# Attention factor from eight strided 32-row products and one eviction, and a longer way for a tile of gates in the ordering table

### What is the reference?

```python
def _mamba(...):                       # per direction, 256 inner channels, 16 states
    def step(h, inp):
        dt_l, B_l, C_l, u_l = inp
        dA = jnp.exp(dt_l[:, :, None] * A)
        h = dA * h + (dt_l * u_l)[:, :, None] * B_l[:, None, :]
        y = jnp.einsum('bds,bs->bd', h, C_l)
        return (h, y)

def _L1_attn_ref(x, W1, b1, w2, b2):   # x: (32, 1408, 128), 16 heads
    f = jnp.einsum('bih,ha->bia', x, W1[:h])
    g = jnp.einsum('bjh,ha->bja', x, W1[h:])
    t = jnp.tanh(f[:, :, None, :] + g[:, None, :, :] + b1)
    scores = jnp.einsum('bija,a->bij', t, w2[:, 0]) + b2[0]
    e = jnp.exp(scores) * flag         # strictly lower triangle
    w = e / (jnp.sum(e, axis=-1, keepdims=True) + 1e-10)
    return jnp.einsum('bij,bjh->bih', w, x)

def _L1_ffn_ref(x, router_w, router_b, expert_w, expert_b):   # 8 experts, top 2
    top_p, top_i = jax.lax.top_k(softmax(x @ router_w + router_b), 2)
    top_p = top_p / jnp.sum(top_p, axis=-1, keepdims=True)
    expert_out = jnp.einsum('bnd,edc->bnec', x, expert_w) + expert_b
    return jnp.einsum('bnk,bnkc->bnc', top_p, take(expert_out, top_i))
```

### Which lines change?

The weights of `f` are no longer repeated 8 times. `w1f` holds them in two forms of 32 columns, one with the 16 heads in the left half and one in the right half, and zeros elsewhere. The product `fr` becomes eight products of 32 rows: each reads every eighth token of the block (64 columns, stride 8), and two of them, left and right, add up in one quarter of the partitions. What lands in PSUM is already the 128 x 64 factor, and one VectorE instruction adds the bias and evicts it. The buffer `FT`, which lay in `OB`, goes, and so does the semaphore `fc_ev`. In the table the job `fc` goes from 1.4 to 0.3.

The table also gets a made-up engine `way` with no instructions: a job `gw` of 3.0 between the gate copy `gl` and the product `gx`. It can shift `gx`, and with it what follows, in the fixed orders.

```diff
@@ -75,7 +75,8 @@
         lnw = sb("lnw", [P, P])
         lnb_ = sb("lnb", [ROW1 + 1, P])
         cen = sb("cen", [P, DIRS * H2])
-        w1r = sb("w1r", [P, 2, IB, HEADS])
+        w1r = sb("w1r", [P, IB, HEADS])
+        w1f = sb("w1f", [P, 2, 2 * HEADS])
         b1c = sb("b1c", [P, 1])
         w2c = sb("w2c", [P, 1])
         b2c = sb("b2c", [P, 1])
@@ -132,7 +133,7 @@
         gsm = sb("gsm", [P, 4])
         rc = sb("rc", [P, 2])
 
-        FT, XHT, OUT = OB, YN, X3
+        XHT, OUT = YN, X3
         cb, ones, lnb = w_dt[ROW1:ROW1 + 1, :, :], CP[ROW1:ROW1 + 1, :], lnb_[ROW1:ROW1 + 1, :]
         CMP, CMQ = (PR[:, :, :].rearrange("p a n -> p (a n)")[:, i * PW:i * PW + MAXT * EXPERTS * EXPERTS]
                     .rearrange("p (t e) -> p t e", e=EXPERTS) for i in range(2))
@@ -233,7 +234,7 @@
             def _(pool):
                 n = 0
                 for t, value in ((ident, 0.0), (gavg, 0.25), (mask8, 1.0), (above, 1.0),
-                                 (earlier, 1.0), (w2b, 0.0), (zero, 0.0), (mhalf, -0.5), (sel, 0.0), (w_dt, 0.0), 
+                                 (earlier, 1.0), (w2b, 0.0), (zero, 0.0), (w1f, 0.0), (mhalf, -0.5), (sel, 0.0), (w_dt, 0.0), 
                                  (CP, 1.0)):
                     pool.memset(t[...], value).then_inc(s_pool0, 1)
                     n += 1
@@ -298,8 +299,9 @@
                         for lo, hi, f in ((0, RANK, 0.5), (RANK, RANK + STATE, 0.25), (RANK + STATE, CPN, 0.5)):
                             did(dve.tensor_scalar(w_cp[:, d, k, lo:hi], w_xp[:, d, k, lo:hi], f, None, ALU.mult))
                         did(dve.tensor_scalar(diag[:, d, k, :], ident[:, :], dD[:, d, k:k + 1], 0.5, ALU.mult, ALU.mult))
-                for g in range(2):
-                    did(dve.tensor_copy(w1r[:, g, :, :], w1[:, g, :].unsqueeze(1).broadcast_to([P, IB, HEADS])))
+                did(dve.tensor_copy(w1r[:, :, :], w1[:, 0, :].unsqueeze(1).broadcast_to([P, IB, HEADS])))
+                for par in range(2):
+                    did(dve.tensor_copy(w1f[:, par, HEADS * par:HEADS * (par + 1)], w1[:, 1, :]))
                 for r in range(4):
                     did(dve.tensor_scalar(w2b[:, r, IB * r:IB * r + IB], mask8[:, :], w2c[:, 0:1], None, ALU.mult))
                 dve.wait_ge(s_act0, 1)
@@ -324,7 +326,7 @@
         def arrange(jobs):
 
 
-            lag = {"pe": 0.2, "dve": 0.15, "act": 0.2, "pool": 0.15, "sp": 2.0}
+            lag = {"pe": 0.2, "dve": 0.15, "act": 0.2, "pool": 0.15, "sp": 2.0, "way": 0.0}
             need = {k: len(set(j[3])) for k, j in jobs.items()}
             after = defaultdict(list)
             for k, j in jobs.items():
@@ -382,7 +384,7 @@
                     busy[e] = False
                     put(events, (now + lag[e], next(tick), 1, e, k))
                     for f in after[k]:
-                        if jobs[f][0] == e and e != "sp":
+                        if jobs[f][0] == e and e not in ("sp", "way"):
                             need[f] -= 1
                             if need[f] == 0:
                                 put(ready[e], (jobs[f][2], next(tick), f))
@@ -390,7 +392,7 @@
                     if k in holder:
                         free_banks.append(holder[k])
                     for f in after[k]:
-                        if jobs[f][0] != e or e == "sp":
+                        if jobs[f][0] != e or e in ("sp", "way"):
                             need[f] -= 1
                             if need[f] == 0:
                                 put(ready[jobs[f][0]], (jobs[f][2], next(tick), f))
@@ -587,7 +589,7 @@
                     add(("xht", i), "pe", 0.28 * nt, at + 6.5 + late, ("xh", i), frees=("xhtc", i))
                     add(("xhtc", i), "act", 0.6, at + 7 + late, ("xht", i))
                     add(("fr", i), "pe", 0.95, at + 7.5 + late, ("xhtc", i), items_of(s - 1) and ("th", items_of(s - 1) - 1) or None, frees=("fc", i))
-                    add(("fc", i), "dve", 1.4, at + 8 + late, ("fr", i))
+                    add(("fc", i), "dve", 0.3, at + 8 + late, ("fr", i))
                     add(("gr", i), "pe", 0.95, at + 8 + late, ("xhtc", i), ("fr", i), items_of(s - 1) and ("th", items_of(s - 1) - 1) or None, frees=("grc", i))
                     add(("grc", i), "act", 0.6, at + 8.5 + late, ("gr", i))
 
@@ -652,7 +654,8 @@
                     add(("gs", m), "sp", 1.0, at + 5.5, ("ptc", m))
                     for k in range(nt):
                         add(("gl", m, k), "sp", 2.5, at + 6 + 3.5 * k, ("gs", m), k and ("out", m, k - 1) or None, k and ("gl", m, k - 1) or None)
-                        add(("gx", m, k), "pool", 2.4, at + 7 + 3.5 * k, ("gl", m, k), ("x3c", m))
+                        add(("gw", m, k), "way", 3.0, at + 6.5 + 3.5 * k, ("gl", m, k))
+                        add(("gx", m, k), "pool", 2.4, at + 7 + 3.5 * k, ("gw", m, k), ("x3c", m))
                         add(("out", m, k), "pe", 2.8, at + 8 + 3.5 * k, ("gx", m, k), frees=("outc", m, k))
                         add(("outc", m, k), "act", 0.25, at + 8.5 + 3.5 * k, ("out", m, k))
                     add(("so", m), "sp", 0.8, at + 8.5 + 3.5 * nt, ("outc", m, nt - 1))
@@ -679,7 +682,7 @@
                 if what in ("gn2", "gn3"):
                     return gn_ev, 2 * key[1] + int(what[2]) - 1
                 one = {"aexp": exp_done, "scale": t2_done, "oc": o_ev, "xhtc": xht_ev,
-                       "fc": fc_ev, "grc": gr_ev, "x3c": x3t_ev, "lgv": lg_ev, "ptc": pt_ev}[what]
+                       "fc": fc_ready, "grc": gr_ev, "x3c": x3t_ev, "lgv": lg_ev, "ptc": pt_ev}[what]
                 return one, key[1] + 1
 
             with nc.Block() as block:
@@ -1126,8 +1129,17 @@
                             a, L = cols(tails[i])
                             A = claim(key)
                             pe.wait_ge(xht_ev, i + 1)
-                            pe.matmul(ps[:, A, 0:L], w1r[:, int(what == "fr"), :, :].rearrange("p i a -> p (i a)"), XHT[:, 0:L],
-                                      start=True, stop=True).then_inc(fr_ps if what == "fr" else gr_ps, 1)
+                            if what == "gr":
+                                pe.matmul(ps[:, A, 0:L], w1r[:, :, :].rearrange("p i a -> p (i a)"), XHT[:, 0:L],
+                                          start=True, stop=True).then_inc(gr_ps, 1)
+                            else:
+                                of = XHT[:, 0:L].rearrange("p (b i) -> p i b", i=IB)
+                                for par in range(2):
+                                    for q in range(4):
+                                        last = pe.matmul(ps[32 * q:32 * q + 32, A, 0:L // IB], w1f[:, par, :], of[:, 2 * q + par, :],
+                                                         start=(par == 0), stop=(par == 1), skip_group_check=True)
+                                        if par == 1:
+                                            last.then_inc(fr_ps, 1)
                         if what == "x3t":
                             m = key[1]
                             A = claim(key)
@@ -1288,16 +1300,11 @@
                         if what == "fc":
                             i = key[1]
                             a, L = cols(tails[i])
-                            dve.wait_ge(fr_ps, i + 1)
+                            dve.wait_ge(fr_ps, 4 * (i + 1))
                             if items_of(tail_s[i] - 1):
                                 dve.wait_ge(th_att, items_of(tail_s[i] - 1))
-                            ft = FT[:, 0:L].rearrange("p (b i) -> p b i", i=IB)
-                            dve.tensor_tensor(ft, ps[:, bank_of[("fr", i)], 0:L].rearrange("p (b i) -> p b i", i=IB),
-                                              mask8[:, :].unsqueeze(1).broadcast_to([P, L // IB, IB]), ALU.mult).then_inc(fc_ev, 1)
-                            dve.wait_ge(fc_ev, i + 1)
-                            f = FC[:, a // IB:(a + L) // IB]
-                            link(dve.tensor_reduce(f, ft, AX.X, ALU.add))
-                            dve.tensor_scalar(f, f, b1c[:, 0:1], None, ALU.add).then_inc(fc_ready, 1)
+                            dve.tensor_scalar(FC[:, a // IB:(a + L) // IB], ps[:, bank_of[("fr", i)], 0:L // IB], b1c[:, 0:1], None,
+                                              ALU.add).then_inc(fc_ready, 1)
                         if what == "ms":
                             m = key[1]
                             a, L = cols(moes[m])
```

More of the change, by code:

```diff
@@ L166, in hybrid_kernel @@
                       "ld_du1 ld_du2 ld_du3 st_bc ld_b0 ld_b1 ld_c0 ld_c1 dt_marked da_ready dbu_done scan_done hc_done y_sum g_done o_ps o_ev ow_ready p_link ge_done rank_done var_y rstd_y xt_ps t12_ev "
-                      "var_t rstd_t xh_ready xht_ps xht_ev fr_ps fc_ev fc_ready gr_ps gr_ev th_att sc_mm exp_done mask_done "
+                      "var_t rstd_t xh_ready xht_ps xht_ev fr_ps fc_ready gr_ps gr_ev th_att sc_mm exp_done mask_done "
```

(4 more changed lines are left out.)

### What did one profiled run look like?

The page is one execution under the profiler, slowest core; times in us unless marked ns, Lnnn a source line. Parts: engine busy times, 40 slices in busy tenths (PEclk is TensorE's granted clock), DMA queues, the critical chain, the costliest instruction groups (busy, mean ns, idle before and its releaser), DMA issues. The chain is left out here.

```text
span 13974.7 us, 193328 instructions
## 1 busy us (share of the span) xinstructions
PE 10733.9 (77%) x58860; PEld 4796.3 (34%) x58860; DVE 11965.9 (86%) x15733; ACT 11447.8 (82%) x21393; POOL 9741.4 (70%) x6198
## 2 busy tenths in 40 slices
PE   4777787777777777877777777877777777777776
PEld 1233333333333333333333333333333333333333
DVE  7889888898988989888898888888889888898983
ACT  4888888888888888888888887888878888888886
POOL 5677767676766777767777677776677677777773
PEclk7888888888888888888888888888888888888887
DMA  4455555555555555555555555554555455555552
GB/s 139 152 154 159 157 153 157 155 156 156 156 154 157 154 153 163 154 154 159 152 160 154 156 158 150 158 152 153 156 153 157 151 153 153 158 154 154 159 156 69
DMA packets 1470461, 2133.60 MB, mean 153 GB/s; under 512 B 85555, under 2 KB 1447916, under 8 KB 1469294
## 3 DMA queue, kind: packets, MB, share of 16 engines
q1 hardware_dynamic: 1469294, 2120.00, 50.4%
HBM read 1898.05 MB, written 221.65 MB: 152 GB/s over the span
## 5 line engine op out<-in xcount | busy, mean ns | idle before, releaser
L832 POOL TENSOR_TENSOR DBU<-RR,BR 128x924 f32<-128x924 f32 (+1 forms) x3072 | 6708.8, 2190 | 2557.8 <-DVE ps L1209 2084.3
L1209 DVE TENSOR_TENSOR_SCAN ps<-ps,DBU 128x484 f32<-128x484 f32 (+1 forms) x6144 | 6714.1, 1127 | 889.0 <-ACT ps L889 446.9
L947 ACT ACTIVATE THS<-GR,FC 128x512 f32<-128x512 f32 (+6 forms) x10752 | 5754.6, 598 | 306.5 <-PE ps L1081 243.6
L889 ACT ACTIVATE ps<-RR,aneg 128x484 f32<-128x484 f32 (+1 forms) x6144 | 3803.2, 642 | 861.2 <-DVE HC L1219 678.1
L1219 DVE TENSOR_TENSOR HC<-ps,CR 128x924 f32<-128x924 f32 (+1 forms) x3072 | 3481.4, 1134 | 180.7 <-PE ps L1033 95.7
L1081 PE MATMUL ps<-THS,w2b 128*32 128x512 f32 (+8 forms) x21504 | 2563.8, 549 | 1369.1 <-ACT THS L947 1199.7
L1033 PE MATMUL ps<-HC,sel 128*32 128x484 f32 (+1 forms) x12288 | 1687.5, 670 | 199.0 <-DVE HC L1219 198.2
L1045 PE MATMUL ps<-XP,w_conv 128*128 128x462 f32 (+1 forms) x3088 | 1451.3, 615 | 82.0 <-PEq L1369 29.5
L1081 PEld LDWEIGHTS ps<-THS,w2b 128*32 128x32 f32 x21504 | 556.5, 115 | 2720.5 <-ACT THS L947 1732.3
L840 POOL TENSOR_TENSOR PR<-PR,X3T 128x1024 f32<-128x1024 f32 x352 | 830.6, 2360 | 790.9 <-DMA PR<-hand_g 753.5
L1045 PEld LDWEIGHTS ps<-XP,w_conv 128*128 128x128 f32 x3088 | 604.4, 205 | 909.2 <-issue 712.6
(11 more groups left out here) (128 smaller groups left out, 10663.5 us busy)
## 6 DMA issues: line engine op xcount, KB each, us to landing
RR<-hand SPq DMA_DIRECT2D x4096, 231.0 KB
RR<-hand SPq DMA_DIRECT2D x2056, 242.0 KB
PR<-hand_g SPq DMA_DIRECT2D x352, 512.0 KB, 6.1
BR<-hand_bc SPq DMA_DIRECT2D x256, 231.0 KB
CR<-hand_bc SPq DMA_DIRECT2D x256, 231.0 KB
hand<-DT SPq DMA_DIRECT2D x128, 462.0 KB, 4.9
hand<-SP SPq DMA_DIRECT2D x128, 462.0 KB, 5.9
BR<-hand_bc SPq DMA_DIRECT2D x130, 242.0 KB
```

Source lines behind the costliest of these rows:

```text
L832: pool.tensor_tensor(DBU[:, K % 2, :, 0:w], RR[:, K // 2 % 2, 1, g % 2, 0:w].unsqueeze(1).broadcast_to([P, NSH, w]), BR[:, u % 2, :, 0:w], ...
L889: act.activation(ps[:, DA_BANK + K % 2 * NSH + j, 0:w], RR[:, K // 2 % 2, 0, g % 2, 0:w], ACT.Exp, scale=aneg[:, d, HALF * hb + 2 * t + pa ...
L947: act.activation(THS[:, t % RING, 0:width(p, q)], GR[:, start_of(p, q):edges(p)[1]], ACT.Tanh, bias=FC[:, 16 * kt + 4 * q + r:16 * kt + 4 ...
L1209: dve.tensor_tensor_scan(a, a, DBU[:, K % 2, j, 0:w], 0.0, ALU.mult, ALU.add).then_inc(scan_done, 1)
```

### How fast was the old version?

| what | value |
|---|---|
| measured time | 14014.29 us |
| the profiled execution's own time | 13976.45 us |
| its span | 13974.7 us |
| VectorE (DVE) busy | 11965.9 us, 86% |
| ScalarE (ACT) busy | 11447.8 us, 82% |
| TensorE (PE) busy | 10733.9 us, 77% |
| GpSimd (POOL) busy | 9741.4 us, 70% |
| granted TensorE clock | 0.842 |
| one product of `fr` or `gr` (L1129), median | 594 ns, its weight load 190 ns |
| weight load of 128 x 32 at L1081, mean | 115 ns |
| copies of the gates, 512 KB each | x352, 6.1 us from issue to landing |
| ScalarE waits for VectorE's bias (L1300) | 47.7 us, 41 times |

### What happened to the run time?

Change in run time: -1.4%.

The kernel with the change takes 13808.2 us (median of 4 runs, 13783.84 to 13834.54) against 14007.9 us for the kernel before: a ratio of 0.9857, with a 95% interval from 0.9836 to 0.9878. That is 200 us less.

A forecast was written before the change was run, and what follows sets the result against it. The prediction took VectorE, busy 86% of the span, as nearest to a limit. It summed 14014 - 110 (factor work) - 100 (gate waits) = 13804 us, with a range of 13640 to 13970 us.

The forecast's parts named there:

- VectorE's work: Factor eviction on VectorE: one narrow instruction for three saves 185 us over 96 blocks, 60% counted as gain, 110 us.
- 40 us more of TensorE's time: Factor product on TensorE: eight narrow products for one wide cost perhaps 0.4 us more per block; nothing counted.
- The gates' place: GpSimd's gate product ranked 3 us later in the table: its 753.5 us wait falls by two thirds, 100 us counted.
- The failed step: VectorE's 435.9 us of waits for GpSimd: a third comes back, about 145 us, of which 100 us counted.
- the filled hole: GpSimd's stall ahead of the gate product, 753.5 us in 289 waits: a recurrence multiplication was to fit in there.
- The strongest way to slower: New table delays the experts' chain; TensorE or ScalarE waits 880 us, a third reaching VectorE: 14094 us; slower had chance 0.08.

### Why the time was forecast right and one step of the reasoning was wrong

**The measured outcome and its cause.** The change makes the kernel 1.43% faster, 200 us, from two things that each gain alone: less VectorE work for the attention factor, and a new fixed order of all engines that the longer way for the gates brings. With the new factor work alone, every engine in the order of before, the kernel took 13933.7 us against 14031.8 us, 98 us less. With the longer way for the gates alone in the ordering table it took 13902.6 us, 129 us less. They don't simply add up. The product of the two ratios, 0.9914 and 0.9903, would be 0.9818, and together they give 0.9857; with the new work in the order of the way alone it was 0.9897. The change has a third part, 0.3 us instead of 1.4 for the factor's eviction in the table: with the new work but without the way it cost 96 us (14029.9 against 13933.7 us), and together with the way it cost nothing that can be seen.

**VectorE's work: right.** The forecast took 185 us of work away and counted 60% of it as gain, 110 us. The three groups of 90.8, 61.8 and 61.6 us became one of 25.0 us, so 189.2 us went. In the unchanged order 98 us of it came through. How much comes through is a property of the order, though. With 0.3 instead of 1.4 for this job in the table and no way, the same work took 14029.9 us, no gain at all.

**TensorE: wrong in sign, without weight.** The forecast expected 40 us more of TensorE's time for eight small products in place of a wide one that it put at 594 ns. That is the median of one record, and the profile has two records for each product; a wide one is busy for 1.22 us and eight small ones together for 0.62 us, about 58 us less over the 96 blocks. Their 1536 records of 286 ns would be 439 us one after another and take 59.6 us, so they overlap; the 192 records of the wide ones, 134 us one after another, take 117.5 us. The Trainium skill, "TensorEngine Tiling (Array Packing)", section Key Properties, says that different tiles of the array can load weights and multiply in parallel; the rows agree. The forecast counted nothing for TensorE, and its sum didn't suffer.

**The gates' place: wrong in mechanism, near in size.** The failed step is the one that took a third of VectorE's 435.9 us of waits for GpSimd back, because GpSimd would no longer stand before the gate copies, and counted 100 us of it. GpSimd's wait for the gate copies did fall by two thirds and more, from 753.5 to 209.9 us. VectorE's wait for GpSimd fell by only a tenth, to 392.6 us, and its wait for ScalarE rose from 446.9 to 519.4 us: its scans waited 29 us longer for the two together. What fell instead are VectorE's waits for TensorE's sums over states, from 253.9 to 114.0 us; how much of the gain is theirs wasn't tested, and in two reshuffled orders that gained nothing they fell too, to 196.3 and 209.8 us. Three runs show that the filled hole isn't the source:

- With each gate product moved behind the next multiplication on GpSimd alone, the wait fell to 226.2 us and the kernel became 3% slower, 14462.9 us. The experts' products were held up, and with them the next gate copy (1416.3 us of waiting at the queue, 867.8 before) and the recurrence's copies behind it (1044.0 us, 331.7 before).
- With 3.5 instead of 3.0 for the way the wait was 180.1 us, the lowest of all, and the time 14092.0 us, slower than before.
- With 1.5 the wait was 316.7 us and the time 13810.6 us, as fast as the whole change, with the old factor work.

So it is partly luck that the sum hit within 5 us: 100 us were counted for a mechanism that didn't bring them, and the new order brought 129 us alone. The two parts alone make 227 us, of which 200 us were left together.

The Trainium skill, "Perfetto Trace Analysis", section Tensor Engine Instruction (MATMUL, LD_WEIGHTS), calls ScalarE, VectorE and GpSimd strict FIFO. By that rule a job too early in the order holds all behind it, and the trace agrees: one scan stood for 3.95 us behind a gate product that waited 5.34 us for its copy. A job too late holds its consumers on their own engines in the same way. The forecast had that only as its way to slower; it happened with GpSimd reordered alone, and at the end of each body with 3.5.

**What is open.** The order's part is a sum of gains and losses of 3 to 8 us at fixed places of each body of 192 steps: 5 to 8 us shorter in steps 112 to 127, 5 to 8 us longer in steps 76 to 91 with 3.0 and 3.5. The last four steps with the pause at the barrier went from 37.0 to 31.6 us, half of the 11.0 us that a body gained. Reordering the end of the body alone brought nothing (14015.6 against 14024.9 us), and the last result's store then came late. In the whole change ScalarE comes there with fewer tanh left; which of the earlier moves does that was not separated. One wait goes along with the result: VectorE's for the sums over states before the gating was 66.8 to 86.3 us in the four reshuffled orders that are faster than the kernel before (the whole change, the same with 1.4 for the factor, and the way alone at 3.0 and at 1.5), and 120.6 us or more in the others (158.2 us before, 146.1 us with 3.5). That it is a cause is not shown.

The granted clock is open too. It was 0.842 in both profiled executions, so it doesn't explain the 200 us. But with 1.5 for the way the four runs had 0.847 to 0.850, and with the new work in the old order 0.844 to 0.847, where the kernel before beside them had 0.836 to 0.844 and was faster at the higher values (14054.6 us at 0.837, 13989.6 us at 0.844). Whether some of those gains came by the clock, or the clock by the order, was not separated.

**The other side.** The strongest way to slower, a reshuffle that holds TensorE and ScalarE behind late gates, was forecast at 14094 us. It didn't happen with this change. With GpSimd alone reordered it did, and the kernel took 14462.9 us. With 3.5 for the way it took 14092.0 us, close to that number but by another path: ScalarE waited 287.0 us for the experts' products, less than the 347.6 us before the change. What shows there is the end of the body, where the experts' products stood ahead of the last sums over states, at a granted clock of 0.5, and VectorE waited 6.5 us for the sums, on the mean of 14 bodies, instead of 2.7 us with 3.0. The chance of 0.08 for slower was low for an entry whose neighbours range from -210 to +71 us.

### What carries over to other kernels?

Where a table on the host fixes all orders, measure less work in the old order first, and treat each new order as a draw that may take back or add a per cent. An entry nearer to the measured duration isn't a promise of a better order: 0.3 for a job that takes 0.26 us undid the whole gain of the work. A wait that is emptied on one engine is no gain until the engine that sets the pace shows less idle time, and a product with its buffer, copy and consumers has to be moved on all its engines together: moved on GpSimd alone it cost 431 us. Several values of such an entry should be timed before one is kept; here a smaller one gave with no other change what the whole change gave.

### What did the runs show of the hardware that was not expected?

Eight strided fp32 products of 128 x 32 weights by 64 columns keep TensorE busy for 0.62 us per set, half of the 1.22 us of one product of 128 x 128 weights by 512 columns, although they stream the same number of columns in sum.

The mean granted clock hides where in the order the clock is low. It was 0.839 in the profile with 3.5 for the way and 0.843 with 3.0. Yet with 3.5 sixteen records of the experts' products at the end of a body ran at 0.5 and took 3.6 us in each of the 14 bodies looked at, and with 3.0 they ran at 0.9 to 1.0 and took 1.9 to 2.1 us.
